# Turning decayed keys through DRAM and VectorE instead of TensorE, in a gated delta-rule layer

### What does this kernel compute?

```python
def step(carry, inp):                       # one token, all heads; DH = 64
    S, R = carry
    q_t, k_t, v_t, a_t, aR_t, b_t, g_t = inp
    kn = k_t / max(norm(k_t), 1e-12)
    pred = einsum('bhji,bhj->bhi', S, kn)
    r = clip(v_t - pred, -1, 1)
    S = a_t[..., None] * S
    kp = einsum('bhd,bhde->bhe', kn, S)
    S = S + b_t[..., None, None] * kn[..., None] * (v_t - kp)[..., None, :]
    o = einsum('bhji,bhj->bhi', S, q_t)
    R = aR_t[..., None] * R
    kpR = einsum('bhd,bhde->bhe', kn, R)
    R = R + g_t[..., None, None] * kn[..., None] * (r - kpR)[..., None, :]
    o = o + einsum('bhji,bhj->bhi', R, q_t)
    return ((S, R), o)
...
x = x + attention(xn) + ffn(xn)             # attention: scan of step, then times Wo, plus xn
```

### What does the change do?

The 48 identity matmuls (`turn_kend`) and the two copies out of PSUM (`copy_kend`) are gone. ScalarE writes `kend` in another order, with the 32-token halves of a chunk outermost; SyncE writes it to DRAM with one transfer (`keys_out`) and reads it back with four (`keys_in`), which exchange 32-blocks between partitions; one VectorE transpose of 32x32 blocks (`turn_keys`) completes the turn. `kendT` has two buffers in place of three. All `body(k)` of the engines are written in a new order, and some steps take place in the body of a neighbouring quad. Nothing else is computed differently.

```diff
-            kendT = ringb("kendT", 3, 4 * (T - C))
+            kend_in = sbb("kend_in", 4 * (T - C))
+            kendT = ringb("kendT", 2, 4 * (T - C))
...
+        k_dram = nc.dram_tensor("k_dram", (2, 4, SUB, 4 * (T - C)), F32).ap()
...
+            def keys_out(n):
+                need(sp, "kend", n + 1)
+                need(sp, "k_in", (n - 1) * 4 * 16)
+                sp.dma_start(k_dram[n % 2].rearrange("e d t -> (e d) t"), kend[:, :]).then_inc(s["k_out"], 16)
+
+            def keys_in(n):
+                need(sp, "k_out", (n + 1) * 16)
+                need(sp, "kT", n)
+                for h in range(2):
+                    for j in range(2):
+                        e = 2 * h + j
+                        sp.dma_start(v3(kend_in[e * SUB:(e + 1) * SUB, :], 2),
+                                     k_dram[n % 2, 2 * h:2 * h + 2, :, j * 2 * (T - C):(j + 1) * 2 * (T - C)].rearrange("i d t -> d i t")).then_inc(s["k_in"], 16)
...
             def body(k):
-                b = on(k + 2)
+                b, l = on(k + 2), on(k + 1)
+                if l:
+                    lanes_out(k + 1)
...
                 if b:
                     blocks_out(k + 2, 0)
                     blocks_out(k + 2, 1)
+                    keys_out(k + 2)
                     lanes_in(k + 2)
-                    lanes_out(k + 2)
...
+                if l:
+                    keys_in(k + 1)
...
-            def turn_kend(n):
-                need(pe, "kend", n + 1)
-                need(pe, "kn", min(n + 2, NQ))
-                need(pe, "vt_sb", min(n + 2, NQ))
-                for y in range(2):
-                    for m in range(6):
-                        for h in range(2):
-                            ins = pe.matmul((PA0, PA1)[y][hd[h], m * DH:(m + 1) * DH], kend[hd[h], (y * 6 + m) * C:(y * 6 + m + 1) * C],
-                                            ident[hd[h], hd[h]], start=True, stop=True)
-                    ins.then_inc(s["kT_ps"], 1)
...
             def s_s(n, c):
                 need(pe, "sy_sb", 4 * n + c + 1)
-                need(pe, "kT_sb", 2 * n + 2)
+                need(pe, "kT", n + 1)
...
+            def turn_keys(n):
+                need(dve, "k_in", (n + 1) * 4 * 16)
+                need(dve, "rs_ps", 3 * (n - 1))
+                dve.transpose(v4(kendT[n % 2][:, :], 12, 2).rearrange("p m i d -> p i m d"), v4(kend_in[:, :], 2, 12)).then_inc(s["kT"], 1)
...
             def to_end(n):
                 need(act, "kdiag", n + 1)
                 need(act, "kfar", n + 1)
-                need(act, "kT_ps", 2 * n)
+                need(act, "k_out", n * 16)
                 for m in range(4):
                     for c in range(3):
                         o = (m * NCH + c) * 96 + SUB
-                        ins = act.activation(kend[:, (m * 3 + c) * C:(m * 3 + c + 1) * C], Kt[:, o:o + C], ACT.Copy,
+                        ins = act.activation(v4(kend[:, :], 2, 12)[:, :, m * 3 + c], v3(Kt[:, o:o + C], 2), ACT.Copy,
                                              scale=ek[:, 6 * T + m * NCH + c:6 * T + m * NCH + c + 1])
                 ins.then_inc(s["kend"], 1)
-
-            def copy_kend(n):
-                need(act, "rs_ps", 3 * (n - 2))
-                for y in range(2):
-                    need(act, "kT_ps", 2 * n + y + 1)
-                    act.activation(kendT[n % 3][:, y * 2 * (T - C):(y + 1) * 2 * (T - C)], (PA0, PA1)[y][:, 0:2 * (T - C)], ACT.Copy).then_inc(s["kT_sb"], 1)
...
```

More of the change, by code:

```diff
@@ L73 @@
     "kk": "k's operands", "kp": "k's operands of the predictions", "qq": "q's operands", "kf": "k against the state", "ea1": "one over S's gate", "kfull": "operands against the state",
-    "kend": "k decayed to the chunk's end", "kT_ps": "turned in PSUM (2)", "kT_sb": "turned in SBUF (2)",
+    "kend": "k decayed to the chunk's end", "k_out": "it is in DRAM", "k_in": "back with its halves of tokens on partitions (4 DMAs)", "kT": "turned",
     "pr_ps": "products in PSUM (6 a quad)", "pr_sb": "masked in SBUF (6 a quad)", "n_sb": "N times beta or gamma (2 a quad)",
@@ L319, in body @@
             def body(k):
-                b = on(k + 2)
+                b, l = on(k + 2), on(k + 1)
+                if l:
+                    lanes_out(k + 1)
+                if on(k + 4) and (k + 4) % B == 0:
+                    load_weights(k + 4)
+                if on(k) and (k) % B == 0:
+                    load_wo(k)
+                if on(k - 2) and k - 2 >= (QD - 1) * B:
+                    store(k - 2)
                 if b:
@@ L453, in project_kq @@
                 need(pe, "w_loaded", (n // B + 1) * 16)
-                need(pe, "kT_sb", 2 * (n - 1))
                 need(pe, "kn", n)
@@ L592, in s_s @@
                         o = (p * 3 + c) * C
-                        ins = pe.matmul(SB[hd[h], 2 * P + p * DH:2 * P + (p + 1) * DH], kendT[n % 3][hd[h], o:o + C], pc(yS[c % 2], p)[hd[h], :],
+                        ins = pe.matmul(SB[hd[h], 2 * P + p * DH:2 * P + (p + 1) * DH], kendT[n % 2][hd[h], o:o + C], pc(yS[c % 2], p)[hd[h], :],
                                         start=True, stop=True)
@@ L650, in r_s @@
                         o = (6 + p * 3 + c) * C
-                        ins = pe.matmul(RB[hd[h], 2 * P + p * DH:2 * P + (p + 1) * DH], kendT[n % 3][hd[h], o:o + C], pc(yR[c % 2], p)[hd[h], :],
+                        ins = pe.matmul(RB[hd[h], 2 * P + p * DH:2 * P + (p + 1) * DH], kendT[n % 2][hd[h], o:o + C], pc(yR[c % 2], p)[hd[h], :],
                                         start=True, stop=True)
@@ L679, in body @@
             def body(k):
-                a, b, l, d, e = on(k + 3), on(k + 2), on(k + 1), on(k), on(k - 1)
+                a, b, l, d, e, f = on(k + 3), on(k + 2), on(k + 1), on(k), on(k - 1), on(k - 2)
+                if f:
+                    r_s(k - 2, 2)
+                    s_p(k - 2, 3)
+                if e:
+                    level1_zd(k - 1)
+                if f:
+                    s_o(k - 2, 3)
+                if l:
+                    products(k + 1, 0)
+                if f:
+                    r_w(k - 2, 3)
+                if e:
+                    s_y(k - 1, 0)
+                if b:
+                    norms(k + 2)
+                if e:
+                    s_s(k - 1, 0)
+                if f:
+                    r_y(k - 2, 3)
+                if l:
+                    products(k + 1, 1)
+                if e:
+                    s_p(k - 1, 0)
+                if l:
+                    products(k + 1, 2)
+                if f:
+                    r_o(k - 2, 2)
+                if e:
+                    r_y(k - 1, 0)
+                    s_w(k - 1, 1)
+                if f:
+                    r_o(k - 2, 3)
+                if l:
+                    products(k + 1, 3)
+                if e:
+                    s_y(k - 1, 1)
+                if l:
+                    products(k + 1, 4)
+                if e:
+                    s_o(k - 1, 0)
+                    s_s(k - 1, 1)
+                    r_s(k - 1, 0)
+                if f:
+                    project_out(k - 2)
                 if e:
                     s_p(k - 1, 1)
-                    r_s(k - 1, 0)
+                    r_w(k - 1, 1)
                 if l:
-                    turn_kend(k + 1)
+                    products(k + 1, 5)
                 if e:
+                    r_o(k - 1, 0)
                     s_w(k - 1, 2)
-                    r_w(k - 1, 1)
+                if b:
+                    project_v(k + 2)
+                if e:
+                    s_y(k - 1, 2)
                     s_o(k - 1, 1)
-                    s_y(k - 1, 2)
                     r_y(k - 1, 1)
-                    r_o(k - 1, 0)
+                    s_s(k - 1, 2)
+                    s_o(k - 1, 2)
                 if a:
@@ L695, in body @@
                 if e:
-                    s_s(k - 1, 2)
+                    r_s(k - 1, 1)
+                    s_p(k - 1, 2)
                 if d:
@@ L699, in body @@
                 if e:
-                    r_s(k - 1, 1)
+                    r_w(k - 1, 2)
                 if a:
@@ L703, in body @@
                 if e:
-                    s_p(k - 1, 2)
+                    s_w(k - 1, 3)
                 if d:
@@ L707, in body @@
                 if e:
-                    r_w(k - 1, 2)
-                    s_o(k - 1, 2)
+                    r_y(k - 1, 2)
+                    s_y(k - 1, 3)
+                    r_o(k - 1, 1)
                 if a:
                     project_r(k + 3)
[L712 to L718, removed]
                 if d:
                     level1_nx(k)
[L721 to L764, removed]
             for k in range(-3, LAST + 3):
@@ L1006, in body @@
             def body(k):
[L1007 to L1058, removed]
+                a, b, d, e = on(k + 3), on(k + 2), on(k), on(k - 1)
                 if d:
@@ L1061, in body @@
                 if e:
-                    s_state(k - 1, 2)
```

(108 more changed lines are left out.)

### What does the profiler show before the change?

One profiled execution on the slowest core, in us unless ns is written; L12 is line 12 of the kernel. 1 busy time (PEld: TensorE's weight loads), 2 busy tenths in 40 slices (PEclk: granted clock), 3 DMA queues, 4 the chain that ended last, 5 costly groups with the idle time before them and its releaser, 6 DMA issues.

```text
span 2338.5 us, 120262 instructions
## 1 busy us (share of the span) xinstructions
PE 2266.3 (97%) x52544; PEld 1909.1 (82%) x52544; DVE 1692.4 (72%) x3727; ACT 1240.2 (53%) x2391; POOL 1189.3 (51%) x2384
## 2 busy tenths in 40 slices
PE   8999996999999999999999999999999999999997
PEld 3454544898888888988888898898898998888887
DVE  5411017888888788888888888888887888888874
ACT  3333236555555555555555655555565555555540
POOL 0010006666656655666666566666665666666641
PEclk9999997999999999999999999999999999999999
DMA  3000001221112222222112121111212222222221
GB/s 92 0 1 0 21 1 20 42 39 39 37 36 39 46 39 42 39 40 39 38 37 49 38 42 39 37 35 38 39 36 50 39 42 43 44 41 41 42 46 25
DMA packets 306501, 84.92 MB, mean 36 GB/s; under 512 B 280384, under 2 KB 303040, under 8 KB 305984
## 3 DMA queue, kind: packets, MB, share of 16 engines
q1 hardware_dynamic: 304784, 74.89, 16.3%
q10 hardware_dynamic: 1200, 2.36, 0.3%
HBM read 41.53 MB, written 35.65 MB: 33 GB/s over the span
## 4 chain that ended last, share of the span: by engine, by line
PE 91%; DMA 3%; POOL 2%; issue 1%; DVE 1%; SPq 1%; ACT 1%; POOLq 0%; ACTq 0%; DVEq 0%
PE bank L516 12%; PE bank L392 5%; PE bank L539 5%; PE bank L530 5%; PE bank L405 5%; PE bank L496 4%; PE bank L560 3%; PE bank L551 3%; PE bank L478 3%; PE bank L675 3%; PE bank L467 3%; PE bank L616 3%; PE bank L473 3%; PE bank L485 3%; PE bank L458 3%; PE bank L593 3%
## 5 line engine op out<-in xcount | busy, mean ns | idle before, releaser
L1144 POOL TENSOR_TENSOR lane_t<-lane_n,lane_x 128x15 f32<-128x15 f32 (+7 forms) x960 | 318.8, 332 | 371.7 <-DMA lane_n<-n_dram 301.5
L1147 POOL TENSOR_TENSOR lane_x<-lane_x,lane_t 128x15 f32<-128x15 f32 (+7 forms) x960 | 335.6, 350 | 75.2
L516 PE MATMUL bank<-kq,Kt 64*64 64x96 f32 x8192 | 361.5, 232 | 0.6
L516 PEld LDWEIGHTS bank<-kq,Kt 64*64 64x64 f32 x8192 | 315.2, 135 | 3.4 <-issue 3.3
L1343 ACT ACTIVATE oS<-bank 128x512 f32<-128x512 f32 x64 | 38.2, 597 | 351.9 <-PE bank L664 351.9
L1118 POOL TENSOR_TENSOR KQF<-efull,kn 128x768 f32<-128x768 f32 x64 | 124.3, 1942 | 186.4 <-ACT efull L1298 186.4
L1267 ACT ACTIVATE ea<-bank,nba 128x256 f32<-128x256 f32 x256 | 107.5, 471 | 193.1 <-PE bank L478 136.9
L1320 ACT ACTIVATE kend<-Kt,ek 128x64 f32<-128x64 f32 x768 | 189.8, 341 | 0.0
L924 DVE COPY_PREDICATED AS<-cst,bank 128x384 f32<-128x384 int32 x256 | 142.6, 582 | 31.1 <-PE bank L516 28.3
L873 DVE TENSOR_TENSOR_SCAN cum<-rst,dk 128x512 f32<-128x512 f32 x128 | 153.5, 1241 | 0.2
L1129 POOL TENSOR_TENSOR Kt<-ek,kn 128x512 f32<-128x512 f32 x64 | 115.5, 1805 | 71.1 <-ACT ek L1311 71.1
(11 more groups left out here) (158 smaller groups left out, 6338.4 us busy)
## 6 DMA issues: line engine op xcount, KB each, us to landing
XF<-x_dram SPq DMA_DIRECT2D x256, 64.0 KB, 2.3
lane_n<-n_dram SPq DMA_DIRECT2D x128, 124.0 KB, 2.8
x_dram<-lane_x SPq DMA_DIRECT2D x128, 124.0 KB, 2.4
n_dram<-AS SPq DMA_DIRECT2D x256, 32.0 KB, 2.0
n_dram<-AR SPq DMA_DIRECT2D x256, 32.0 KB, 1.7
wt<-in_win SPq DMA_DIRECT2D x4, 640.0 KB, 4.9
out_y<-acc SPq DMA_DIRECT2D x16, 128.0 KB, 2.0
hw<-in_h1T SPq DMA_DIRECT2D x1, 1024.0 KB, 11.7
```

The lines of the kernel that those rows point to most:

```text
L516: ins = pe.matmul(v3(dst[hd[h], o:o + kinds * C], kinds)[:, :, i * SUB:(i + 1) * SUB], Kt[hd[h], m * 96 + i * SUB:m * 96 + i * SUB + C], r ...
L1144: pool.tensor_tensor(tv, lane_n[:, m * SUB + m + 1:m * SUB + BASE].unsqueeze(2).to_broadcast([L, rows, m + 1]), xv[:, m, 0:m + 1].unsqueez ...
L1147: pool.tensor_tensor(xv[:, m + 1:, 0:m + 1], xv[:, m + 1:, 0:m + 1], tv, ALU.subtract).then_inc(s["lane_step"], 1)
```

### What were the times without the change?

| | |
|---|---|
| time, median of 3 runs | 2342.6 us (2341.97 to 2350.55) |
| profiled execution, its own time | 2340.59 us |
| its span in the trace | 2338.5 us |
| TensorE matmuls busy (PE) | 2266.3 us, 97% |
| TensorE weight loads busy (PEld, overlap PE) | 1909.1 us, 82% |
| VectorE busy (DVE) | 1692.4 us, 72% |
| ScalarE busy (ACT) | 1240.2 us, 53% |
| GpSimd busy (POOL) | 1189.3 us, 51% |
| TensorE's granted clock, mean | 0.987 of full |
| transfers of the blocks to invert, issue to landing, median | 1.7 to 2.8 us |

### What was predicted before the run?

TensorE was taken to set the pace: 2342.6 us less 104.7 us of removed matmuls gives 2237.9 us, and about 15 us given back through VectorE's later answers makes 2253 us, range 2232 to 2295.

### Faster or slower?

The edit saved 2.7% of the run time.

The changed kernel takes 2278.91 us (median; 2267.54 to 2290.87) against 2342.28 us: 63 us less, a ratio of 0.973 [0.969, 0.977]. It lies inside the range, 26 us above the predicted 2253 us. The profiled execution took 2290.87 us, the longest of those timed.

What follows compares the result with a forecast made beforehand.

Steps and rivals of the forecast that it cites:

- the turns' time lies on the path that sets the end: TensorE: waits for almost nothing, so removing 48 small matmuls a quad, 1.64 us, shortens the path that sets the end.
- the condition that TensorE stays as full: TensorE, whole run: 2342.6 - 104.7 = 2237.9 us holds only if it stays as busy as before.
- 104.7 us as the price of the turns: TensorE: the 48 small matmuls removed from each quad take 104.7 us in all, subtracted whole from 2342.6 us.
- VectorE's fuller stream gives back 15 us: Chains of the two recurrences: with VectorE at 90% its answers come later, giving back about 15 us.
- the way through DRAM costs nothing: Five added transfers a quad land within some 3 us; turned K is wanted a whole quad later, so no wait.
- The way to the other side: VectorE's idle time in the recurrence's chain cannot be filled; 59 us of transposes lengthen quads, about 2402 us; chance of slower 0.08.

### Why the prediction's mechanism held and its sizes did not

The main cause is the TensorE time that the 48 identity matmuls took, set free by an order in which nothing else takes over. Both halves are needed, and the runs show it. The changed kernel with 48 idle matmuls put back takes 2358 us instead of 2279. The order before with 40 of the 48 turns left out gains only 1.4%. The order before with the way through DRAM and VectorE's transpose in place of the turns is 2.0% slower than the kernel before, at 2382 us. New order and freed time together give 2.7%.

**That the turns' time lies on the path that sets the end**, because TensorE waits for almost nothing: right in the new order, too simple in the old one. An engine that is 99% busy has no waits to show, but the next limit can be close below it. Here it was a ring of waits between VectorE and TensorE of 29.20 us, against 29.74 us of TensorE's shortest quads. No wait of the profile before tells it, but the distance from a value to its use does. The turns stood just ahead of the matmuls that need VectorE's clipped values `rS`, as the timeline of the kernel before shows (start us, us):

```profile
1160.90 0.29 DVE L970 TENSOR_SCALAR rS<-bank 128x128 f32<-128x128 f32 x1
...
1161.88 0.40 PE L570 MATMUL bank<-Sst,KQF 64*64 64x64 f32 x8
```

The values are ready 0.69 us before their use. With 40 turns left out in the old order the matmuls start 0.11 us after them, after a wait of TensorE, so that about 0.58 us could come back there; the shortest quads became 0.54 us shorter. The prediction gave the order no term of its own, only the condition that TensorE stays as full; that the condition held is the new order's work, and without it the forecast would have had the wrong sign.

**104.7 us as the price of the turns** is the term that was mis-sized. It is the busy time of the matmuls, and the end of a group's last matmul overlaps what follows. The timeline of the kernel before shows one group and its follower (start us, us):

```profile
1160.43 1.61 PE L496 MATMUL bank<-cst,kend 64*64 64x64 f32 x48
1161.88 0.40 PE L570 MATMUL bank<-Sst,KQF 64*64 64x64 f32 x8
```

Busy 1.61 us, but the next starts after 1.45 us. The mean quad became 1.34 us shorter in a stretch without disturbance, which is 86 us for 64 quads: the prediction's 104.7 us was 19 us too much, the larger part of the 26 us by which it was too low.

**That VectorE's fuller stream gives back 15 us**: something was given back, 86 - 63 = 23 us, but the runs do not show that reason. With a transpose of 32 columns in place of 768 the changed kernel keeps its ratio, 0.973, and a quad is only 0.05 us shorter. That 15 and 23 us lie near each other is luck. The trace shows where time went in the profiled execution. The first copy of the outputs starts at 463.6 us, before at 458.9, though this start varies up to 475.6 us between the traces of the runs. And single waits of TensorE occur late in the run, some followed by half clock, as in this timeline of the kernel after:

```profile
1636.86 0.27 PE L637 MATMUL bank<-Rst,KQF 64*64 64x64 f32 x1 [1.02 <-issue]
```

and the window behind it in the same run (stretch and its us; busy us of PE, PEld, DVE, ACT and POOL; granted clock, DMA share, GB/s):

```profile
1636.00:1656.00 20.00, 19.14 (x323) 16.29 (x325) 9.84 (x22) 8.29 (x12) 9.88 (x30) 0.57 0.18 46
```

The clock was 0.57 there and the quad took 37.3 us. Over the whole run it averaged 0.987 in the profiled execution before and 0.975 to 0.985 in the changed kernel's executions. Which of these waits and clock stretches belong to the change and which to chance no run settles; that share of the 23 us stays open.

**That the way through DRAM costs nothing**: right as far as the times show. Without its 320 transfers the ratio is the same 0.973, though DMA's busy share rose from 0.20 to 0.29. That nothing waits for it was not quite so: VectorE waited 9.9 us in all for the turned keys' data, and once TensorE waited behind it, as the timeline of the kernel after shows:

```profile
2035.28 0.98 DVE L959 STREAM_TRANSPOSE kendT<-kend_in 128x768 f32<-128x768 f32 x1 [3.41 <-DMA kend_in<-k_dram]
...
2036.66 0.54 PE L637 MATMUL bank<-Rst,KQF 64*64 64x64 f32 x8 [1.76 <-DVE Rst L998]
```

From 2036 to 2044 us the granted clock was 0.57, and that quad took 35.0 us.

**The way to the other side, VectorE's transposes lengthening every quad to 2402 us**: it did not happen: in the new order the quads became shorter, and cutting the transpose to 32 columns changes them by 0.05 us. In the old order the sign was right and the mechanism only in part. Usual quads were 30.67 us there, 1.47 us above the 29.20 us of the old order with 40 turns left out. The transpose is 0.43 us of it by the run that shortened it to 32 columns; the other 1.04 us match a product on VectorE that went from 1243 to 2290 ns beside GpSimd's work. GpSimd came first there because ScalarE, freed of its two copies, delivered earlier. This last part is read from the timelines; no run tested it.

### What carries over to other kernels?

Price work removed from a saturated engine by the distance from its first start to the start of what follows, not by busy time. Then look for the next ring of waits: for the work that stands just behind the removed one, read in the profile before how long ahead of its use its operand is ready (0.69 us here), as no more than that comes back there. A cheap run that leaves the work out, with all else as it was, shows whether the order must be changed with it. A freed engine delivers earlier, so check which of two other engines now starts first where they disturb each other.

### What did the runs show of the hardware?

VectorE's and GpSimd's elementwise work from SBUF hold each other up: the product of q takes 1.22 us when it starts first and 2.30 us when GpSimd's product of 128x512 started 0.16 us earlier; GpSimd's copy of 128x256 behind that product takes 1.41 us in place of 0.40. The Trainium skill says so on the page SBUF — State Buffer, section Who interferes with whom: a VectorE instruction with two SBUF inputs contends with a GpSimd instruction that reads SBUF, and whichever starts first goes on while the other waits. These traces agree.

The new order also alternates logarithm and exponential on ScalarE more often: 4 function-table loads a quad in place of 2, some 164 us of ScalarE's time more. ScalarE is 60% busy; no run left these loads out, so that they cost no time is not shown. ScalarE by line, after:

```profile
L1293 ACT ACT_TABLE_LOAD x128 | 164.2, 1283 | 91.3 <-PE bank L547 90.1
...
L1281 ACT ACT_TABLE_LOAD x65 | 83.4, 1283 | 1.2
L1299 ACT ACT_TABLE_LOAD x64 | 82.1, 1283 | 1.1
```

The Trainium skill, on the page ScalarE: Activation LUTs, section What ACT_TABLE_LOAD costs, gives about 1283 ns for a load; the trace agrees.

TensorE's granted clock fell to the lower level (1.2 GHz) after waits as short as 1.0 us, for 17 us in the case shown (0.57 of full from 1636 to 1656 us), and after one of 2.55 us at 790 us of the same run it did not fall (1.00 from 790 to 810 us).
